# Choosing rounds of VectorE unbroken; places and gather moved between the last compressed tiles

## The edit

The 16 rounds run without a tile between them until the last two. The other maxima and shares of the eight tiles go between the passes behind the rounds. On TensorE the transposes of the places follow tile 5's context, the gather of batch 0 follows tile 6's and that of batch 1 tile 7's; ScalarE copies each gathered batch in the same turn of its loop.

```diff
# TensorE: places() and gather(b) are the old code as functions
+                    if n == HC - 3:
+                        places()
+                    if n == HC - 2:
+                        gather(0)
+                    if n == HC - 1:
+                        gather(1)
                 tile_output(HC - 1)
-                pe.wait_ge(place_ready, 1)
-                for t in range(TB):
-                    last = nc.tensor.transpose(pPC[:, t, :], ...)
...
-                    last.then_inc(sel_mm, 1)
# ScalarE
                     tile_ctx(n)
+                    if n >= HC - 2:
+                        b = n - HC + 2
+                        act.wait_ge(sel_mm, b + 1)
+                        nc.scalar.copy(selR[:, b], pJ[:, b, 0:H]).then_inc(sel_out, 1)
                 tile_put(HC - 1)
# VectorE (before: from round 7 on, one tile_max or tile_share behind every operation)
+                for i in range(ROUNDS):
+                    ch.link(nc.vector.max(best[:, :], work[:, :]))
+                    if i == ROUNDS - 2:
                         tile_max(0)
+                    if i == ROUNDS - 1:
+                        tile_share(0)
                     ch.link(nc.vector.match_replace(work[:, :], best[:, :], work[:, :], -3e38))
+                    if i == ROUNDS - 2:
+                        tile_max(1)
+                tile_share(1)
+                tile_max(2)
                 ch.link(... above ...)
+                tile_share(2)
                 ch.link(... equal ...)
                 ch.link(... need ...)
                 ch.link(... tensor_tensor_scan ...)
+                tile_max(3)
                 ch.link(... scalar_tensor_tensor ...)
+                tile_share(3)
                 ch.link(... tensor_tensor ...)
+                tile_max(4)
                 ch.link(... tensor_tensor_scan ...)
+                tile_share(4)
+                tile_max(5)
                 nc.vector.tensor_tensor(srow, cum, above, ALU.mult).then_inc(place_ready, 1)
+                tile_share(5)
+                tile_max(6)
                 dve.wait_ge(place_T, 1)
...              # PC, then the one-hot of batch 0
+                tile_share(6)
+                tile_max(7)
+                tile_share(7)
                 tile_max(HC)
```

More of the change, by code:

```diff
@@ L454, in tile_output, with places, gather @@
                     last.then_inc(out_mm, 1)
+                def places():
+                    pe.wait_ge(place_ready, 1)
+                    for t in range(TB):
+                        last = nc.tensor.transpose(pPC[:, t, :], srow[:, t * P:(t + 1) * P], ident[0:B, 0:B])
+                    last.then_inc(place_T, 1)
+                def gather(b):
+                    pe.wait_ge(proj_out, len(units))
+                    for t in range(TB):
+                        if b:
+                            pe.wait_ge(onehot1, t + 1)
+                        else:
+                            pe.wait_ge(onehot0, t + 1)
+                        last = nc.tensor.matmul(pJ[:, b, 0:H], OH[:, b, t, :], base[:, b * TB + t, :],
+                                                start=(t == 0), stop=(t == TB - 1))
+                    last.then_inc(sel_mm, 1)
                 nc.tensor.transpose(pS32, GS[:, :, 3], ident[:, :]).then_inc(s32_T, 1)
@@ L468, in _ @@
                     tile_context(n)
-                tile_output(HC - 1)
-                pe.wait_ge(place_ready, 1)
-                for t in range(TB):
[L472 to L482, removed]
-                    last.then_inc(sel_mm, 1)
+                    if n == HC - 3:
[4 more added lines that the diff above has]
+                        gather(1)
+                tile_output(HC - 1)
                 for b in range(B):
@@ L573, in _ @@
                     tile_ctx(n)
+                    if n >= HC - 2:
+                        b = n - HC + 2
+                        act.wait_ge(sel_mm, b + 1)
+                        nc.scalar.copy(selR[:, b], pJ[:, b, 0:H]).then_inc(sel_out, 1)
                 tile_put(HC - 1)
-                for b in range(B):
-                    act.wait_ge(sel_mm, b + 1)
-                    nc.scalar.copy(selR[:, b], pJ[:, b, 0:H]).then_inc(sel_out, 1)
                 for b in range(B):
@@ L635, in _ @@
                 dve.wait_ge(srow_in, 32 * B)
-                FIRST = 2 * (SEL // 8) - 2 * HC - 1
-                def tile_beside(k):
-                    if k == 0:
+                ROUNDS = SEL // 8
+                for i in range(ROUNDS):
+                    ch.link(nc.vector.max(best[:, :], work[:, :]))
+                    if i == ROUNDS - 2:
                         tile_max(0)
[L642 to L650, removed]
+                    if i == ROUNDS - 1:
+                        tile_share(0)
                     ch.link(nc.vector.match_replace(work[:, :], best[:, :], work[:, :], -3e38))
-                    tile_beside(2 * i + 1 - FIRST)
+                    if i == ROUNDS - 2:
+                        tile_max(1)
+                tile_share(1)
+                tile_max(2)
                 least = best[:, 7:8]
```

## The program it belongs to

```python
compressed = blocks @ Wc + bc                       # 2 batches, 512 blocks each
comp_out = _adjust(_attend(compressed, Wq, bq, Wk, bk, Wv, bv), L)
scores = (hidden_states @ Ws + bs)[..., 0]          # 2 batches x 2048 tokens
_, idx = jax.lax.top_k(scores, 128)
idx = jnp.sort(idx, axis=-1)
selected = jnp.take_along_axis(hidden_states, idx[..., None], axis=1)
sel_out = _adjust(_attend(selected, Wq, bq, Wk, bk, Wv, bv), L)
...
combined = jnp.concatenate([comp_out * gates[..., 0:1], sel_out * gates[..., 1:2], win_out * gates[..., 2:3]], axis=-1)
```

## Baseline

| what | value |
|---|---|
| time, median of 3 (lowest to highest) | 1843.02 us (1841.25 to 1846.3) |
| profiled execution: its time / its span | 1846.72 / 1844.3 us |
| mean granted TensorE clock of the span | 0.952 |
| PE / DVE / ACT / POOL busy, share of the span | 92% / 67% / 51% / 30% |
| choosing rounds on VectorE: `max` (L649), `match_replace` (L651) | 16 each, median 2279 and 2264 ns, first at 61.2, last at 182.3 us |
| first pass after the rounds (L656) starts | 184.64 us |
| one-hot of batch 0, VectorE (L671), 16 operations | 206.54 us, for 3.50 us |
| one-hot of batch 1, GpSimd (L365), 16 operations | 206.69 us, for 9.62 us |
| 180 to 190, 190 to 200, 200 to 210 us: PE busy | 5.00, 0.00, 4.89 us |
| the same stretches: granted TensorE clock | 0.92, 0.50, 0.50 |
| first instruction of stage 4 on an engine | 240.64 us |

### One profiled run, no edit

How to read it: one execution, slowest core, us unless ns; L and a number is a source line. 1 busy time by engine, 2 the same in 40 slices (tenths; PEclk the granted TensorE clock), 3 DMA queues, 4 the chain that set the end, 5 groups by cost and what they waited for, 6 DMA issues and landing times. The chain is left out here.

```text
span 1844.3 us, 29824 instructions
## 1 busy us (share of the span) xinstructions
PE 1704.6 (92%) x9161; PEld 854.3 (46%) x9161; DVE 1228.1 (67%) x3173; ACT 940.3 (51%) x2059; POOL 561.2 (30%) x846
## 2 busy tenths in 40 slices
PE   6999589697999999999999999999898599999996
PEld 6436456362333333333333333332487255555554
DVE  5737547778988888888888888885187243333342
ACT  3123035252676776767677676766676233333332
POOL 4000533483353230302103030000067344444443
PEclk9999799796999999999999999999997699999999
DMA  5000000102303003030300303000058577777774
GB/s 152 1 0 1 1 1 1 24 12 47 59 2 58 2 2 58 2 58 2 51 9 1 58 2 58 2 2 2 27 182 262 166 134 129 129 130 130 131 128 71
DMA packets 252588, 105.41 MB, mean 57 GB/s; under 512 B 208585, under 2 KB 248338, under 8 KB 252434
## 3 DMA queue, kind: packets, MB, share of 16 engines
q1 hardware_dynamic: 229632, 77.77, 20.3%
q0 software_dynamic: 13296, 18.23, 5.8%
q10 hardware_dynamic: 9506, 7.52, 1.3%
HBM read 30.49 MB, written 23.67 MB: 29 GB/s over the span
## 5 line engine op out<-in xcount | busy, mean ns | idle before, releaser
L1513 ACT ACTIVATE prob<-pS 128x512 f32<-128x512 f32 (+3 forms) x1280 | 597.7, 534 | 257.6 <-PE pS L1388 135.0
L1591 DVE TENSOR_REDUCE mx<-pM 128x1 f32<-128x512 f32 x768 | 503.1, 686 | 70.5 <-PE pM L1368 66.8
L1368 PE MATMUL pM<-KT,QT 96*128 96x512 bf16 (+3 forms) x1280 | 444.8, 358 | 9.8 <-DMA QT<-Qt 7.1
L1384 PE MATMUL pS<-QT,KT 99*128 99x512 bf16 (+3 forms) x1280 | 417.3, 351 | 3.3 <-ACT prob L1513 2.7
L1403 PE MATMUL pO<-prob,VV 128*32 128x512 f32 (+3 forms) x2560 | 301.2, 542 | 14.6 <-ACT prob L1513 14.3
L1587 DVE CUSTOM_DVE_ANT_0 junk<-pM,mask_row 128x128 bf16<-128x128 f32 (+3 forms) x512 | 241.6, 484 | 51.6 <-PE pM L1368 48.2
L2271 PE MATMUL pH<-w13T,QKV 128*128 x568 | 257.1, 596 | 20.1 <-ACT QKV L2297 20.1
L1368 PEld LDWEIGHTS pM<-KT,QT 96*128 96x128 bf16 x1280 | 124.3, 98 | 270.5 <-DVE mx L1591 110.0
L2330 DVE TENSOR_TENSOR QKV<-QKV,pH 128x512 f32<-128x512 f32 x71 | 48.8, 688 | 237.9 <-issue 205.4
L1291 POOL CAST mpart<-mneg 128x16 bf16<-128x16 f32 x32 | 6.8, 211 | 655.9 <-DVE mneg L1599 655.9
L1384 PEld LDWEIGHTS pS<-QT,KT 99*128 99x128 bf16 x1280 | 123.6, 98 | 143.9 <-ACT prob L1513 79.0
(11 more groups left out here) (324 smaller groups left out, 2136.2 us busy)
## 6 DMA issues: line engine op xcount, KB each, us to landing
raw<-in_ffn_w_dram SPq DMA_DIRECT2D x48, 256.0 KB, 3.9
QKV<-queue SPq DMA_DIRECT2D x71, 136.0 KB, 2.6
x<-_attn_hidden_states_dram SPq DMA_DIRECT2D x32, 128.0 KB, 2.4
out_dram<-x ACTq DMA_DIRECT2D x8, 512.0 KB, 4.6
QKV<-QKV SPq DMA_TRANSPOSE x142, 3.2
QT<-mrow SPq DMA_DIRECT2D x128, 3.0 KB
out_dram<-QKV POOLq DMA_INDIRECT x71, 3.8
wc_s<-in_attn_Wc_dram ACTq DMA_DIRECT2D x1, 1024.0 KB
```

What stands on the lines that cost most here:

```text
L1368: last = nc.tensor.matmul(pM[:, bank, 0:w], QT[0:ROWS, par, h, qt * P:(qt + 1) * P], KT[0:ROWS, par, 512 * part:512 * part + w], start=Tru ...
L1384: last = nc.tensor.matmul(pS[:, p % NSC, lo:512], KT[0:ROWS + 3, par, kt * P:(kt + 1) * P], QT[0:ROWS + 3, par, h, 512 * c + lo:512 * c + ...
L1513: nc.scalar.activation(prob[:, n % 3, h, lo:512], pS[:, p % NSC, lo:512], ACT.Exp, scale=SCALE).then_inc(s.head_exp, 1)
L1591: nc.vector.reduce_max(mx[:, h, qt, part:part + 1], pM[:, plan.bank[item], 0:w], AX.X).then_inc(s.unit_max, 1)
```

## A guess before measuring

The prediction took VectorE to bind stage 3's end; rounds moved into its idle time would end the stage near 217.3 us against 240.3, 23 us less, or 1820 us. It predicted 1821 us, range 1815 to 1829.

## Timing with the edit

Change in run time: -1.2%.

The changed kernel takes 1819.74 us (median of 4 runs, 1816.77 to 1826.02) against 1842.79 us before (median of 4, 1841.25 to 1846.3): 23.05 us less, a ratio of 0.9877 with a 95% interval of 0.9846 to 0.9907. In microseconds the interval is 17 to 28 (1842.79 x 0.0093 and x 0.0154). The two profiled executions lie further apart than the medians, with spans of 1844.3 and 1816.0 us: before's took 1846.72 us, longer than any of the four timed runs, and after's 1818.47 us.

What follows compares the result with a forecast made beforehand.

Steps and rivals of the forecast that it cites:

- choosing rounds in idle time: VectorE before tile 0's maximum: six more rounds of about 4.7 us fit the 30.76 us idle, fourteen ending near 127 us.
- The tiles keep their pace: Stage 3's tile loop: two rounds and the passes fit between tiles; tile 5's maximum stays near 164.6 us.
- 36 us for the places: End of VectorE's choosing in stage 3: places ready near 168 us instead of 204.35 us, 36 us sooner.
- only 23 of them: End of stage 3: VectorE near 217.3, GpSimd near 215 us, against 240.3 before, 23 us less.
- 201.2, 14.8 and 1.1: VectorE's end: second gather's end 201.2, 14.8 us from gather to last add, 1.1 us for tile 7's output and copy.
- The delay by the one-hot: VectorE: batch 0's one-hot (3.5 us) ahead of tile 7's maximum delays it to about 180.7 us.
- The clock as a rival: TensorE awaiting places before the change: clock fell to half; kept busy, stage 3 ends 10 us or more sooner; no chance given.
- The way to slower: Stage 3's tile loop: gather stalls it at half clock, stage ends 10 us later, 1853 us; slower given 0.02.
- the needed 33 us: New waits in stage 3's tile loop that the slower case, 1853 us, would need.

## Review

### Why the prediction was right

**The main cause: choosing rounds in idle time.** VectorE waited 30.76 us for the first compressed tile's scores with half its choosing rounds undone. Six more rounds and the `max` of a seventh now run there, 30.0 us of work; the places are ready 36.9 us sooner, and the stage ends 23.95 us sooner (216.69 instead of 240.64 us). With VectorE's order changed alone, and places and gather left behind the last tile, the stage ended 20.5 us sooner and the kernel took 1823.83 us (0.989 times the kernel before, 0.9865 to 0.9915). So most of the gain comes by VectorE's order alone. That order also puts tile work behind the places; no run parts this from the filling, but VectorE's busy times do: of the 36.9 us, 30.0 are work moved into the idle time, 5.1 less waiting behind it, and 1.7 work for the tiles that now comes later. With the whole change but that idle time left empty the kernel took 1851.26 us, 1.0048 times the kernel before (1.003 to 1.0067): the new order gains nothing without the filling. That run also held up every tile by 30.5 us or more, so it doesn't price the filling alone.

**The tiles keep their pace.** The prediction held that TensorE and ScalarE set it, so that passes of 2.3 to 4.4 us between the maxima would cost nothing. Right: the sixth tile's maximum began at 164.61 us against 164.62 us before.

**Where the 36.9 us went.** The prediction forecast 36 us for the places and let only 23 of them arrive at the end, because TensorE turns the places behind tile 5's context, VectorE's one-hot delays tile 7, and two gathers and a context then stand in a row. Its marks were 174.6 us for the end of context 5 (the turning began at 174.47), 191.2 for the first gather's end (190.57), 201.2 for the second's (200.64), 217.3 for VectorE's end (216.40) and 215 for GpSimd's (214.17): each late by 0.1 to 0.9 us. (Its terms for VectorE's end, 201.2, 14.8 and 1.1, give 217.1 and not 217.3.) The delay by the one-hot was shown alone: with the maximum of tile 7 ahead of it, gathers and stage end came 2.35 us sooner, 2.0 us of them by the exchange.

**What places and gather between the tiles added.** 3.5 us of the 23.95 (220.18 with VectorE's order alone against 216.69 us). It is not the matmuls' overlap as such: with VectorE's order alone the second gather ended near the same time (14.05 us from 187.10 us on, 201.15 against 200.64 us). It is GpSimd, whose one-hot began at 186.81 us there and at 176.03 us in the change, and whose ten adds of 2.35 us behind it then set the end of the stage (219.86 against 214.17 us). Behind that later end stage 4 also began at a clock of 0.50, as in the kernel before, and its first exponential came at 232.71 us instead of 226.53 us: 3.5 us from the stage's end and 2.7 us from its clock. The medians of the two kernels lie 4.1 us apart (1823.83 and 1819.74 us).

**What the prediction left out.** The start of stage 4: before, it ran at a granted clock of 0.50, after at 1.00, and its first exponential came 2.85 us sooner after the stage's first instruction. Five matmuls whose result nobody reads, put at the end of stage 3, gave the old kernel the same (9.85 instead of 12.7 us). With them the forecast would have been 26 us (23 + 2.85), and the marks of the traces give 26.8. The medians show 23.05 us and the interval 17 to 28, so the times do not tell these apart; how much of these 2.85 us arrives at the end in the median run stays open. That the medians meet the forecast's 23 so closely is thus in part luck.

**The clock as a rival.** Before, TensorE was idle from 185.5 to 204.4 us and then ran at a granted clock of 0.50 up to 212 us. The transposes of the places took 1.86 us there and 1.15 us in the change, and the first gather took 9.8 us, the second 6.9 us. In stage 3 this was worth little: 0.7 us by the transposes, and for the first gather 0.51 us, since GpSimd was busy with its one-hot until then and waited only so long for it. With VectorE's order changed alone the clock held at 1.00 (180 to 200 us), so these 1.2 us are part of its 20.5 us.

**The way to slower.** The prediction's strongest way to a slower kernel was a tile loop stalled by the gather between its tiles, at half clock. A wait of 2.78 us is there, but it was not the gather's: it is that of tile 6's context, which stood ahead of the first gather and waited for ScalarE, behind the maximum of tile 7 that the one-hot held up. The clock held at 1.00, and nothing like the needed 33 us came up.

### What to carry to other kernels

Look for an engine that is idle ahead of its first use in a pipeline while it still owes independent work: rounds that ran there cost the tiles nothing here (the sixth tile's maximum at 164.61 against 164.62 us), while the same rounds between the tiles had held back all that hung on their result. Then follow the freed time link by link, since only part of it arrives: here 36.9 us became 23.95, because the result had to wait for its turn in TensorE's program order, a one-hot stood in front of a maximum, and both gathers and a context then came in a row; with VectorE's order alone a row of adds on GpSimd was the limit. When a short operation that a pipeline waits for stands behind a long one that nobody waits for yet, exchange them: here that was worth 2.0 us more.

### What the runs showed of the hardware that was not expected

The same gap on TensorE did not always cost the clock. Behind a wait of 2.78 us, tile 6's context ran at full clock in the changed kernel (2.05 us, granted clock 1.00 from 181 to 184 us); behind a wait of 2.77 us, in the kernel with the idle time left empty, it took 3.60 us (0.57 from 214 to 218 us). What made the difference stays open. And 18 us of matmuls whose result nobody reads, put into the old kernel and kept up until 202.9 us at a clock of 1.00, did not hold the clock through the short transposes and the waits behind them (1.23 and 0.70 us): it fell to 0.62 in the stretch from 204 to 208 us and to 0.53 from 208 to 212 us.

A multiply of 128x1 on VectorE, which takes 0.16 us among the compressed tiles, took 2.20 us beside GpSimd's adds, before and after alike. In the timeline of the changed kernel:

```profile
211.98 2.20 DVE L622 TENSOR_TENSOR rs<-rs,GS 128x1 f32<-128x1 f32 x1
```

It ends at 214.18 us, and GpSimd's last add, two inputs as well, at 214.17 us. The Trainium skill, in "SBUF — State Buffer", section "Who interferes with whom", says that a tensor_tensor of VectorE with both inputs in SBUF contends with GpSimd's reads, and calls the ports that the two share an exclusive lock. The trace agrees, with these two ends 0.01 us apart, and so does that of the kernel with VectorE's order changed alone, where the multiply took 1.94 us and ended at 212.98 us, beside an add that ended at 212.97 us; no run here takes GpSimd's adds away to show it alone.
